# Gates carried with the scattered rows and applied to the experts' results

**Profile.** One profiled execution on the slowest core, in us unless ns is written; L12 is line 12 of the kernel. 1 busy time (PEld: TensorE's weight loads), 2 busy tenths in 40 slices (PEclk: granted clock), 3 DMA queues, 4 the chain that ended last, 5 costly groups with the idle time before them and its releaser, 6 DMA issues. The chain is left out here.

```text
span 5634.9 us, 70010 instructions
## 1 busy us (share of the span) xinstructions
PE 4927.7 (87%) x20389; PEld 2637.3 (47%) x20389; DVE 2426.3 (43%) x4863; ACT 1520.3 (27%) x3682; POOL 1893.8 (34%) x1964
## 2 busy tenths in 40 slices
PE   8999999813199888989999999959999999999999
PEld 4656666811144444444444444434444444444444
DVE  0002224799432222222222222256766666666663
ACT  2233334642033232323333333311111111111111
POOL 0000000120777777777200000034454444434450
PEclk9999999956599999999999999979999999999999
DMA  8887777911455555555322222244443444434341
GB/s 166 186 181 194 193 193 197 274 47 40 150 167 176 175 175 175 176 175 175 100 68 68 68 67 68 68 160 140 137 167 127 134 134 159 143 123 138 125 136 41
DMA packets 1026391, 786.64 MB, mean 140 GB/s; under 512 B 592849, under 2 KB 934786, under 8 KB 1022082
## 3 DMA queue, kind: packets, MB, share of 16 engines
q1 hardware_dynamic: 874546, 421.96, 28.1%
q0 software_dynamic: 84224, 257.01, 14.2%
q10 hardware_dynamic: 67408, 105.16, 5.5%
HBM read 444.05 MB, written 339.75 MB: 139 GB/s over the span
## 5 line engine op out<-in xcount | busy, mean ns | idle before, releaser
L1380 PE MATMUL cp<-padded,taps_o 128*128 128x448 f32 x4032 | 1605.6, 555 | 62.9 <-DVE padded L1568 62.5
L1380 PEld LDWEIGHTS cp<-padded,taps_o 128*128 128x128 f32 x4032 | 769.0, 194 | 802.5 <-issue 765.5
L1134 ACT ACTIVATE hid<-hid_ps,b_cols 128x512 f32<-128x512 f32 (+1 forms) x1056 | 712.5, 681 | 1457.9 <-PE hid_ps L1084 1137.8
L1092 PE MATMUL y_ps<-hid,w_sb 128*128 128x512 f32 (+1 forms) x2112 | 955.5, 596 | 0.4 <-DVE yt L1159 0.4
L1084 PE MATMUL hid_ps<-xt,w_sb 128*128 128x512 f32 (+1 forms) x2112 | 941.5, 589 | 5.0 <-issue 3.3
L1347 POOL DMA_INDIRECT y_ring<-xy,index_o x784 | 797.3, 1017 | 252.6 <-issue 249.3
L450 POOL DMA_INDIRECT xy<-twice,slots x784 | 774.1, 987 | 256.0 <-issue 255.2
L1446 ACT ACTIVATE outb<-cp,shift,s 128x448 f32<-128x448 f32 x224 | 162.3, 725 | 1529.2 <-PE cp L1380 1038.9
L1153 DVE COPY xt<-xt_ps 128x512 f32<-128x512 f32 (+1 forms) x264 | 180.5, 684 | 908.8 <-PE xt_ps L1076 628.9
L1092 PEld LDWEIGHTS y_ps<-hid,w_sb 128*128 128x128 f32 x2112 | 387.9, 194 | 381.5 <-issue 379.5
L371 PE MATMUL cv<-xin,toep 56*56 56x448 f32 x5376 | 545.5, 543 | 16.0 <-ACT rows L316 9.5
(11 more groups left out here) (284 smaller groups left out, 3680.3 us busy)
## 6 DMA issues: line engine op xcount, KB each, us to landing
rows_in<-xy SPq DMA_DIRECT2D x1040, 64.0 KB
xy<-rows_out SPq DMA_DIRECT2D x1040, 64.0 KB
xin<-in_x_dram SPq DMA_DIRECT2D x256, 196.0 KB
conv<-rows ACTq DMA_DIRECT2D x256, 196.0 KB
pix<-conv SPq DMA_DIRECT2D x224, 224.0 KB, 5.1
xn<-hat SPq DMA_DIRECT2D x112, 448.0 KB, 4.4
chunk<-xn POOLq DMA_DIRECT2D x112, 448.0 KB
logits<-xn SPq DMA_DIRECT2D x112, 448.0 KB
```

The lines of the kernel that those rows point to most:

```text
L1092: last = pe.matmul(y_ps[:, 0:cols], w2_sb[e][:, f, :], hid[e % 2][:, f, 0:cols], start=(f == 0), stop=(f == NH - 1))
L1134: act.activation(hid[e % 2][:, f, 0:cols], hid_ps[f][:, 0:cols], ACT.Gelu, bias=b1_cols[:, e * NH + f:e * NH + f + 1]).then_inc(hid_ready, 1)
L1380: last = pe.matmul(cp[i % 2][:, 0:HB * W], taps[:, t, :], padded[b][:, img, hb * HB + kh:hb * HB + kh + HB, kw:kw + W], start=(t == 0), st ...
```

**Starting point.**

| what | value |
|---|---|
| median of 3 runs | 5637.48 us |
| profiled execution, its own time | 5636.68 us |
| span in its profile | 5634.9 us |
| TensorE matmul busy | 4927.7 us (87%) |
| VectorE busy | 2426.3 us (43%) |
| ScalarE busy | 1520.3 us (27%) |
| GpSimd busy | 1893.8 us (34%) |
| moved to or from memory, mean | 140 GB/s |

**Computes.**

```python
xf = layernorm(depthwise_conv7x7(input))            # T = 100352 tokens of 128 numbers
logits = xf @ Wg + bg                               # 8 experts
topv, topi = top_k(logits, 2); wts = softmax(topv)
# tokens in order of priority wts[:, 0]; each expert keeps at most cap = 1.25 * T / 8
h = gelu(einsum('ecd,edf->ecf', eb, W1) + b1)
y = einsum('ecf,efd->ecd', h, W2) + b2
gate = where(keep, wts, 0)
moe = sum over the two experts of yf[slot] * gate
out = input + x_skip + layer_scale * moe
# second layer: pooled attention a_h, a_w; 3x3 convolution of out * a_w * a_h; batch norm; silu
```

**Patch.** The gates, with the split by expert and zeros for dropped tokens, are now worked out in the routing stage (`find_gates`, in two parts), together with 0/1 masks. A half row has 129 numbers: 128 of the token and its gate, so a row of `xy` has 1032 bytes instead of 1024. GpSimd writes the gates into the staging buffer and multiplies the chunk by each half's mask instead of copying it twice; the staging buffers are two instead of three of each kind, and 6 chunks instead of 8 are scattered in the routing stage. VectorE multiplies each block of an expert's result by the loaded gates (four operations instead of one copy for a tile). The output stage adds each half of a chunk in one operation. Biases, the first weights and the identity are loaded and prepared in the routing stage, and the block numbers of the tails are loaded into registers nine at a time.

```diff
-EARLY = 8
+EARLY = 6
+HALF = C + 1
 class Scatter:
-    STAGED = 3
-    DOUBLED = 3
+    STAGED = 2
+    DOUBLED = 2
...
-        self.twice = [sb(f"twice{i}", [128, CHK, 2, C]) for i in range(self.DOUBLED)]
+        self.twice = [sb(f"twice{i}", [128, CHK, 2, HALF]) for i in range(self.DOUBLED)]
...
-        pool.tensor_copy(self.twice[d][:], self.chunk[i][:].unsqueeze(2).to_broadcast([128, CHK, 2, C])).then_inc(self.copied, 1)
+        pool.tensor_copy(self.twice[d][:, :, :, C], self.gates[:, :, :, n])
+        for h in range(2):
+            last = pool.tensor_tensor(self.twice[d][:, :, h, 0:C], self.chunk[i][:],
+                                      self.masks[:, :, h, n].unsqueeze(2).to_broadcast([128, CHK, C]), ALU.mult)
+        last.then_inc(self.copied, 1)
...
         def clear_tails(eng, c0, c1):
-            for c in range(c0, c1):
-                at = eng.value_load(tails_u[0:1, c:c + 1], min_val=0, max_val=ROWS - 128)
-                eng.dma_start(xy[bass.ds(at, 128), :], zeros[:]).then_inc(zeroed, 16)
+            for a in range(c0, c1, 9):
+                at = [eng.alloc_register(f"tail{next(numbers)}") for c in range(a, a + 9)]
+                eng.reg_load(at, tails_u[0:1, a:a + 9])
+                for r in at:
+                    eng.dma_start(xy[bass.ds(eng.snap(r, donate=True, min_val=0, max_val=ROWS - 128), 128), :], zeros[:]
+                                  ).then_inc(zeroed, 16)
...
+            def find_gates(g0, g1):
+                ones_of, all_of = tie[:, :, :, g0:g1], kept[:, :, :, g0:g1]
+                do(dve.tensor_tensor(ones_of, pick0_k[:, :, :, g0:g1], all_of, ALU.mult))
+                bits(code0[:, :, g0:g1], ones_of, ones_of)
+                c0, c1, k0, k1, w0 = code0[:, :, g0:g1], code1[:, :, g0:g1], key0[:, :, g0:g1], key1[:, :, g0:g1], weight0[:, :, g0:g1]
+                lo, hi = (top_k[h][:, :, g0:g1] for h in range(2))
+                do(dve.tensor_tensor(c1, code[:, :, g0:g1], c0, ALU.subtract))
...
+                do(dve.copy_predicated(lo, k0.bitcast(U16), hi))
+                do(dve.copy_predicated(hi, k0.bitcast(U16), w0))
+                for h in range(2):
+                    do(dve.tensor_scalar(masks_k[h][:, :, g0:g1], top_k[h][:, :, g0:g1], 0.0, None, ALU.is_gt))
...
             rank_within(0, GR)
-            do(dve.tensor_tensor(junk_k, pick0_k, kept, ALU.mult))
-            bits(code0, junk_k, junk_k)
...
             dve.wait_ge(class_lower, 1)
+            find_gates(0, G0)
             place_classes(early_bank, early_run[:, :, 0:G0], 0, ALL, 0, G0)
             dve.wait_ge(placed, 1)
             set_slots(0, G0)
             dve.sem_inc(early_set, 1)
+            find_gates(G0, GR)
 # expert_phase
-        rows_in = [sb(f"rows_in{i}", [128, BLOCKS, C]) for i in range(RING)]
+        rows_in = [sb(f"rows_in{i}", [128, BLOCKS, HALF]) for i in range(RING)]
...
-                    sp.wait_ge(turned, t - RING + 1)
+                    sp.wait_ge(out_ready, t - RING + 1)
...
-                dve.tensor_copy(rows_out[e][:, 0:blocks, :], back_ps[:, 0:blocks, :]).then_inc(out_ready, 1)
+                for k in range(blocks):
+                    last = dve.tensor_scalar(rows_out[e][:, k, :], back_ps[:, k, :], rows_in[e][:, k, C:HALF], None, ALU.mult)
+                last.then_inc(out_ready, 1)
...
-                if first and e == 4:
-                    split_gates()
 # output_phase
+                rows = z[ch].rearrange("p (k c) -> p k c", k=CHK)
                 for c in range(2):
-                    for j in range(CHK):
-                        part = z[ch][:, j * C:(j + 1) * C]
-                        last = dve.scalar_tensor_tensor(part, y[ch][:, j, c, :],
-                                                        gates[:, c, bass.ds(j * (PR * NCHK) + n, 1)], part, ALU.mult, ALU.add)
+                    last = dve.tensor_tensor(rows, rows, y[ch][:, :, c, 0:C], ALU.add)
                     last.then_inc((first_added, z_ready)[c], 1)
```

More of the change, by code:

```diff
@@ L1 @@
 from contextlib import ExitStack
-from itertools import count
+import itertools
 import concourse.bass as bass
@@ L31 @@
 SEARCH_STEPS = 24
-EARLY = 8
+EARLY = 6
 CLASSES = E * (E + 1) // 2
+HALF = C + 1
+FAR_KEY = 512.0
 TILES = 33
@@ L407, with __init__ @@
 class Scatter:
-    STAGED = 3
-    DOUBLED = 3
-    def __init__(self, nc, ctx, s, xn, xy, slots):
+    STAGED = 2
+    DOUBLED = 2
+    def __init__(self, nc, ctx, s, xn, xy, slots, gates, masks):
         sb = lambda name, shape, dt=F32: ctx.enter_context(nc.sbuf_tensor(name, shape, dt))
@@ L416, in __init__ @@
         self.xn, self.xy, self.slots = xn, xy, slots
+        self.gates, self.masks = (t[:].rearrange("p h (k g) -> p k h g", k=CHK) for t in (gates, masks))
         self.chunks = s["PR"] * NCHK
         self.chunk = [sb(f"chunk{i}", [128, CHK, C]) for i in range(self.STAGED)]
-        self.twice = [sb(f"twice{i}", [128, CHK, 2, C]) for i in range(self.DOUBLED)]
+        self.twice = [sb(f"twice{i}", [128, CHK, 2, HALF]) for i in range(self.DOUBLED)]
         self.chunk_in = [sem(f"chunk_in{i}") for i in range(self.STAGED)]
@@ L465, in __init__ @@
         self.code, self.code0 = (sb(n, [128, J], BF16) for n in ("code", "code0"))
+        self.masks = sb("masks", [128, 2, J], BF16)
+class Experts:
+    def __init__(self, nc, ctx):
+        sb = lambda name, shape, dt=F32: ctx.enter_context(nc.sbuf_tensor(name, shape, dt))
+        self.w1_sb = [sb(f"w1_sb{e}", [C, NH * 128]) for e in range(E)]
+        self.b1_rows, self.b2_rows, self.scale_col = sb("b1_rows", [E * NH, 128]), sb("b2_rows", [E, C]), sb("scale_col", [C, 1])
+        self.b1_cols, self.b2_cols, self.beta_e = sb("b1_cols", [128, E * NH]), sb("b2_cols", [C, E]), sb("beta_e", [C, 1])
+        self.ident = sb("ident_e", [128, 128])
 class Tables:
@@ L479, in class_of, with route_phase @@
     return a * E - a * (a - 1) // 2 + b - a
-def route_phase(nc, s, logits, xy, slots, picks, tables, scatter):
+def route_phase(nc, s, logits, xy, slots, picks, tables, experts, scatter, ln_beta, W1, b1, b2, layer_scale):
     PR, J, CAP = s["PR"], s["J"], s["CAP"]
@@ L511, in route_phase @@
         assert ALL * J <= 5 * E * J
+        ahead_free = whole[:, ALL * J:ALL * J + 3 * J]
         flags = whole[:, 0:ALL * J].rearrange("p (c k g) -> p c k g", c=ALL, k=CHK)
-        junk = sb("junk", [128, E, J], BF16)
         both = logits[:].rearrange("p e j -> p (e j)").bitcast(BF16)
@@ L518, in route_phase @@
         temp_b = temp.bitcast(BF16)
+        junk = temp_b[:, E * J:2 * E * J].rearrange("p (e j) -> p e j", e=E)
         ahead = by_chunk(temp_b[:, 0:E * J].rearrange("p (e j) -> p e j", e=E))
@@ L522, in route_phase @@
         code, code0 = (t[:].rearrange("p (k g) -> p k g", k=CHK) for t in (picks.code, picks.code0))
+        top_k, masks_k = ([t.rearrange("p (k g) -> p k g", k=CHK) for t in u] for u in (picks.top, [picks.masks[:, h, :] for h in range(2)]))
         slots_k = slots[:].rearrange("p (k g) -> p k g", k=CHK)
         first, rel = (sb(n, [128, J]) for n in ("first", "rel"))
+        code1, key0, key1 = (ahead_free[:, i * J:(i + 1) * J].rearrange("p (k g) -> p k g", k=CHK) for i in range(3))
+        weight0 = both[:, 6 * J:8 * J].bitcast(F32).rearrange("p (k g) -> p k g", k=CHK)
         place = first[:].rearrange("p (k g) -> p k g", k=CHK)
         same, inner = (rel[:].bitcast(BF16)[:, i * J:(i + 1) * J].rearrange("p (k g) -> p k g", k=CHK) for i in range(2))
+        w1_sb, b1_rows, b2_rows, scale_col, b1_cols, b2_cols, beta_e, ident = (
+            experts.w1_sb, experts.b1_rows, experts.b2_rows, experts.scale_col, experts.b1_cols, experts.b2_cols, experts.beta_e,
+            experts.ident)
         ones, ones_b = sb("ones_r", [128, 128]), sb("ones_b", [128, 128], BF16)
@@ L531, in route_phase @@
         keep_on, early_on = sb("keep_on", [128, ALL, GR + 1], BF16), sb("early_on", [128, ALL, G0 + 1], BF16)
-        junk_f = junk[:].rearrange("p e j -> p (e j)").bitcast(F32)
+        junk_f = late[:, 0:E * J].bitcast(F32)
         tie_run = junk_f[:, 0:E * (GR + 1)].rearrange("p (e g) -> p e g", e=E)
@@ L535, in route_phase @@
         run, early_run = sb("run", [128, ALL, GR + 1]), sb("early_run", [128, ALL, G0 + 1])
-        zeros = sb("zeros", [128, 2 * C])
+        zeros = sb("zeros", [128, 2 * HALF])
         rows_i = sb("rows_i", [128, 1], I32)
@@ L574, in route_phase @@
         early_set = sem("early_set")
+        ident_set, bias_in, bias_turned, shift_done, bias_set, w1_in = map(
+            sem, ("ident_e_set", "bias_in", "bias_turned", "shift_done", "bias_set", "w1_in"))
         block = ctx.enter_context(nc.Block())
@@ L598, in _ @@
             sp.wait_ge(zeros_set, 1)
-            for b0, b1 in ((0, FIRST_BLOCK), (LEAST_BLOCKS, ROWS // 128)):
-                sp.dma_start(xy[b0 * 128:b1 * 128, :].rearrange("(a p) c -> p a c", p=128),
-                             zeros[:].unsqueeze(1).to_broadcast([128, b1 - b0, 2 * C])).then_inc(zeroed, 16)
```

(112 more changed lines are left out.)

2 lines of the change are left out of this document (1 added, 1 removed).

**After the run.** New time over old: 0.9792, so faster.

The changed kernel took 5516.0 us (median of 8 runs, 5512.02 to 5520.24) beside 5631.01 us for the kernel before (8 runs): a ratio of 0.9792, 95% interval 0.9781 to 0.9802. The forecast was 5587 us.

The account below looks back on a forecast made before the run. The prediction took TensorE to bound nearly all of the three stages touched. Its terms: 5637 - 20 (before the experts) + 15 (experts) - 45 (output) = 5587 us, range 5510 to 5680.

Parts of the forecast that it names:

- The output stage: Output stage: two adds of 896 replace 1568 small multiply-adds, saving 213 us of VectorE, mostly hidden; 45 us off the kernel.
- should remove part of: Output stage, fourth chunk's sum 7.5 us late: sums ending earlier cut part of TensorE's 5 us idle in some 13 pairs.
- The size of the operations: Output stage: an add of 896 elements takes about 1.0 us, judged by the 3136-element product's 3.42 us.
- The start of the experts: Before the experts: register loads, a removed junk product and early weights shorten the wait before first expert rows; 20 us off.
- the first step named: Before the experts: registers loaded nine at a time, listed first among what shortens the start; no size of its own.
- The experts stage: Experts: two products plus a gate copy replace each chunk's 1.70 us copy, and row pieces may land later; 15 us added.
- the bounds: Experts, GpSimd's two products: equal to half speed per element, 0.2 to 2 us more a chunk, up to 220 us.
- a slower scatter spreads that wait: Experts: TensorE's loss of 102 us in 1100 waiting for rows is spread, not multiplied, by a slower scatter.
- The other side: All scatters, loads and gathers: 1032-byte rows slow them, row waits double, output gains nothing; about 5720 us; slower given 0.22.

**Why the prediction was right in direction and wrong in size.**

The main cause of the gain is the form of the output stage's sums: two adds of 896 elements for a chunk in place of 14 multiply-adds of 128. With these adds alone the old kernel took 5587.8 us beside 5666.5 us (ratio 0.985), and with the 14 operations put back the changed kernel took 5645.2 us (ratio to before 0.9959 instead of 0.979).

**The output stage was forecast 45 us shorter and came out 98 us shorter. This is the term that was mis-sized.** The forecast named the right place: in most pairs of images the fourth chunk's sum came 7.5 us late on VectorE, and TensorE then sat idle 5 us before the pooled product. The step that failed is the next one. It took the late chunk as given, so that earlier sums "should remove part of" the idle time. Where a chunk stayed late, that was right: with the two adds alone in the old kernel nine chunks were late, and behind those 7.4 to 7.5 us late TensorE still idled 3.0 us, 2 us less, about what a chunk's sums became shorter. But in the changed kernel a chunk was late in two pairs instead of 14, and TensorE's idle time before the pooled products fell from 68.6 to 15.9 us, 12.6 us of which stands in the first pair of both kernels.

Two costs of the late chunks were left out besides. After the idle 5 us the granted clock was 0.5 (1.2 GHz of 2.4), and the next bank of the convolution took 9.25 us instead of 7.03 us, so each such wait cost about 7.2 us and not 5.0; all matmuls of the convolution together fell from 1605.6 to 1578.8 us. And three of the first pairs had no such wait but a late third chunk, which made TensorE wait 3.0 us ahead of the next chunk's transposes; such a pair fell from 109.5 to 106.4 us, and all idle time ahead of the transposes fell from 36.0 to 21.1 us. The three sums make 94 of the 98 us. That the late chunks would become rare was not foreseen, and why they did is not shown.

The size of the operations was foreseen: 1.09 us for an add of 896, against an estimate of 1.0. The old operations stood 0.29 us apart (4.0 us for 14); at the pace of a 3136-element product (3.42 us) 128 elements are 0.14 us, so about half of each was not elements. The Trainium skill, in "VectorE: DVE Perf Modes", section "The TRN2 errata — SBUF-src ops pay a fixed extra latency per instruction", gives (N + 151)/0.96 ns for an fp32 two-tensor add. By its formula 1091 ns is the estimate for 896 elements, and the trace agrees with 1088 ns. That the gate's column was chosen by a register did not matter: with a fixed column the 14 operations took 5646.7 us, the same as with the register.

**The start of the experts was forecast 20 us earlier and came 26 us earlier, but not by the first step named.** Block numbers loaded nine at a time, and a product moved behind the tails, should have let GpSimd scatter earlier. The last zero rows were indeed issued 9.5 us sooner (1388.3 instead of 1397.8 us), but little of that was won at their landing: they released GpSimd at 1401.0 us and, in a second trace of the changed kernel, at 1397.3 us, against 1400.0 us before. The gain came from weights and biases prepared during routing. Before, TensorE waited 19.9 us for weights and then worked 13.8 us on the biases ahead of its first rows. From the experts stage's first load, of any kind, to TensorE's first rows it took 38 us before (1505.6 to 1543.4) and 14 us after (1503.1 to 1517.0).

**The experts stage was forecast 15 us longer and was 10 us longer in one comparison of traces, 3 us in another.** The two products took 3.4 us a chunk for 1.7 us of copying, near the slow end of the bounds. The Trainium skill's "GPSIMD Engine Reference", section "3.1 Elementwise — side-by-side cycle accounting", says that an operation with two inputs must fetch them in turn through one port; the trace fits that, with 1.9 ns an element for two inputs and 0.95 ns for one. The scatter ended at 2942 us instead of 2723 us, 219 us later, and yet TensorE's matmuls waited less for rows in the stretch from 1600 to 2700 us, 92 us against 102, and from 1540 us to the end of the stage 111 us against 105: as forecast, a slower scatter spreads that wait more than it adds to it.

**The other side, transfers of 1032-byte rows so slow that the kernel takes about 5720 us, did not come about.** Rows of 1032 bytes alone, in the old kernel, changed nothing: 5665.4 us beside 5666.5 us, ratio 1.0004 (0.9993 to 1.0015).

What stays open: why VectorE learns so late that a chunk is transposed. In the old trace TensorE's transposes are recorded from 4448.93 us for 0.93 us, but VectorE goes on at 4455.67 us, and GpSimd, which waits for the same transposes, at 4455.87 us. ScalarE, which waits for something else, the bank of the convolution recorded as ended at 4449.09 us, goes on at 4455.59 us. Three engines that wait for two different results thus go on within 0.3 us of each other. So it is TensorE's signals that come late, or its recorded ends that are too early, and not VectorE that is slow to follow. It happens in 14 or 15 of the 16 pairs in each of four traces with the old sums, in two pairs in both traces of the changed kernel, in nine chunks with the two adds alone and in three with the two adds and the longer rows. That it goes with the sums' form is shown, how it comes about is not. Whether the longer rows help the new sums to be rid of it was not settled either.

**What to carry to other kernels.**

Many small operations on an engine that is idle half the time can still set the pace, where they stand once a round between two steps of the busy engine; look for the place where the busy engine waits, follow its releaser back, and count what all of it costs, with the half-clock stretch after the wait. If the releaser is itself late for a reason that the trace does not show, price both cases: that it stays late (here 2 us off a wait of 5) and that it is late no more (here all of the wait and of the slow stretch behind it). A slower helper (the scatter, 219 us longer) costs little as long as the engine behind it has other tiles to work on.

**What the runs showed of the hardware.**

GpSimd's products and VectorE's operations took longer where they ran side by side. Timeline of the changed kernel, a scan and the products that ran beside it, and the products of the next chunk:

```profile
1425.74 5.44 DVE L980 TENSOR_TENSOR_SCAN logits<-edge_on,logits 128x1792 f32<-128x1792 bf16 x1
1425.74 6.92 POOL L449 TENSOR_TENSOR twice<-chunk,masks 128x896 f32<-128x896 f32 x2
...
1444.45 3.35 POOL L449 TENSOR_TENSOR twice<-chunk,masks 128x896 f32<-128x896 f32 x2
```

The two products took 6.92 us beside VectorE's two-input operations and 3.35 us later; the scan took 5.44 us, and 3.89 us in the kernel before, where GpSimd was issuing scatters. In two traces of the changed kernel one and the same small VectorE operation took 0.37 us with GpSimd waiting and 1.92 us beside such products.

TensorE's signals reached their waiters long after the recorded end of the work. Timeline of the kernel before, ScalarE, VectorE and GpSimd behind a bank recorded as ended at 4449.09 us and transposes recorded as ended at 4449.86 us:

```profile
4455.59 0.72 ACT L1446 ACTIVATE outb<-cp,shift,s 128x448 f32<-128x448 f32 x1 [13.27 <-remote]
4455.67 1.88 DVE L1536 SCALAR_TENSOR_TENSOR summed<-tp,beta_o,summed 128x896 f32<-128x896 f32 x1 [7.47 <-remote]
...
4455.87 0.20 POOL L1325 TENSOR_TENSOR index_o<-slots,zero_o 128x7 uint32<-128x7 uint32 x1 [2.06 <-remote]
```

VectorE goes on 5.8 us after the transposes here, and 3.9 to 6.0 us after them in 14 of the 16 pairs of this trace. This was not expected and is not explained.
